# Two cross attentions rewritten from one iteration per batch to one running chain of tiles

**Profiler page.** One profiled execution on the slowest core, in us unless ns is written; L12 is line 12 of the kernel. 1 busy time (PEld: TensorE's weight loads), 2 busy tenths in 40 slices (PEclk: granted clock), 3 DMA queues, 4 the chain that ended last, 5 costly groups with the idle time before them and its releaser, 6 DMA issues.

```text
span 2912.7 us, 56163 instructions
## 1 busy us (share of the span) xinstructions
PE 2561.4 (88%) x16858; PEld 1746.8 (60%) x16858; DVE 2085.2 (72%) x2978; ACT 1666.9 (57%) x4971; POOL 1835.1 (63%) x979
## 2 busy tenths in 40 slices
PE   6887999999999998999898888788888888888898
PEld 5655766666766666677665666455555555555555
DVE  4454888888887889887888456566776776676644
ACT  3423766566666665666664213377777777777611
POOL 1133777788777887987777222487777777786400
PEclk9898999999999999999998999699999999999999
DMA  3001000000000000000000100000000000000000
GB/s 133 0 0 33 14 20 21 21 14 15 18 21 18 18 21 19 10 21 18 21 8 9 67 8 1 24 20 15 15 17 15 15 17 15 15 15 5 28 32 10
DMA packets 50823, 58.79 MB, mean 20 GB/s; under 512 B 4788, under 2 KB 48248, under 8 KB 49656
## 3 DMA queue, kind: packets, MB, share of 16 engines
q1 hardware_dynamic: 50680, 56.76, 6.5%
HBM read 55.83 MB, written 0.92 MB: 19 GB/s over the span
## 4 chain that ended last, share of the span: by engine, by line
PE 54%; DVE 21%; issue 12%; ACT 6%; POOL 5%; DVEq 1%; DMA 1%; SPq 0%; POOLq 0%; ACTq 0%
PE PS L700 8%; PE PS L633 6%; PE PS L635 5%; PE PS L634 5%; PE PS L737 5%; PE PS L517 4%; DVE big L1644 4%; DVE big L1672 3%; DVE big L1741 3%; PE PS L757 3%; DVE big L1660 3%; PE PS L1081 2%; DVE ssr L1632 2%; PE PS L691 2%; POOL rkr L2173 2%
## 5 line engine op out<-in xcount | busy, mean ns | idle before, releaser
L2173 POOL TENSOR_TENSOR rkr<-ssr,nhalf 125x16 f32<-125x16 f32 x192 | 651.0, 3404 | 208.4 <-DVE ssr L1724 205.1
L2152 POOL TENSOR_TENSOR rkr<-vek,nhalf 125x16 f32<-125x16 f32 x192 | 587.4, 3059 | 16.0
L633 PE MATMUL PS<-w_hi,c_hi 128*125 128x512 f32 x960 | 492.0, 512 | 14.2 <-issue 5.7
L1660 DVE TENSOR_TENSOR big<-big 125x896 f32<-125x896 f32 (+1 forms) x352 | 425.2, 1208 | 65.9 <-ACT big L1251 59.9
L1278 ACT ACTIVATE big<-big 125x896 f32<-125x896 f32 (+1 forms) x384 | 367.8, 958 | 147.1 <-POOL big L2166 122.2
L635 PE MATMUL PS<-w_hi,c_lo 128*125 128x512 f32 x960 | 387.7, 404 | 0.0
L634 PE MATMUL PS<-w_lo,c_hi 128*125 128x512 f32 x960 | 387.5, 404 | 0.0
L737 PE MATMUL PS<-big 125*128 125x448 f32 x768 | 339.8, 567 | 47.2 <-ACT big L1278 47.2
L1632 DVE TENSOR_REDUCE ssr<-big 125x4 f32<-125x512 f32 x448 | 295.4, 679 | 112.9 <-ACT big L1216 108.7
L2166 POOL TENSOR_TENSOR big<-big 125x672 f32<-125x672 f32 x192 | 345.2, 1800 | 17.9 <-ACT big L1288 17.9
L700 PE MATMUL PS<-big,keyT 128*125 (+2 forms) x768 | 338.5, 565 | 8.3 <-ACT big L1251 8.3
(11 more groups left out here) (247 smaller groups left out, 4606.0 us busy)
## 6 DMA issues: line engine op xcount, KB each, us to landing
big<-in_ctxT_dram SPq DMA_DIRECT2D x128, 187.5 KB, 2.4
big<-in_ctx_dram SPq DMA_DIRECT2D x64, 187.5 KB
big<-in_w_dram SPq DMA_DIRECT2D x1, 2560.0 KB, 9.3
big<-in_wq_x_dram SPq DMA_DIRECT2D x1, 2048.0 KB, 8.1
big<-in_wo_x_dram SPq DMA_DIRECT2D x1, 2048.0 KB, 17.3
big<-in_factors_dram SPq DMA_DIRECT2D x1, 2048.0 KB, 7.7
big<-in_w_dram SPq DMA_DIRECT2D x1, 1280.0 KB, 11.1
big<-in_wkT_x_dram SPq DMA_DIRECT2D x1, 1024.0 KB, 10.1
```

Source lines behind the costliest of these rows:

```text
L633: pe.matmul(out, l_hi, r_hi, start=True, stop=False)
L1660: dve.tensor_tensor(Mx[0:n_rows, :], Mx[0:n_rows, :], Sall[0:n_rows, t, :], ALU.max)\
L2152: pool.tensor_tensor(rkr[0:CR, t % 6, :], vek[0:CR, t % 2, :], nhalf[0:CR, 0:H], ALU.pow)\
L2173: pool.tensor_tensor(rkr[0:n_rows, t % 6, :], ssr[0:n_rows, t % 2, :], nhalf[0:n_rows, 0:H], ALU.pow)\
```

**Old kernel.**

| what | before |
|---|---|
| median of three executions | 2909.47 us |
| profiled execution, its own time | 2914.53 us |
| span of the profile | 2912.7 us |
| TensorE busy | 2561.4 us (88%) |
| VectorE busy | 2085.2 us (72%) |
| GpSimd busy | 1835.1 us (63%) |
| ScalarE busy | 1666.9 us (57%) |

**Computes.**

```python
def _L0_xattn_ref(hidden_states, encoder_hidden_states, Wq, Wk, Wv, Wo, gq, gk):   # 16 heads of 128
    q = (hidden_states @ Wq).reshape(B, Sq, H, D)
    k = (encoder_hidden_states @ Wk).reshape(B, Skv, H, D)
    v = (encoder_hidden_states @ Wv).reshape(B, Skv, H, D)
    q = rmsnorm(q, gq)
    k = rmsnorm(k, gk)
    scores = jnp.einsum('bqhd,bkhd->bhqk', q, k) * scale
    attn = jax.nn.softmax(scores, axis=-1)
    out = jnp.einsum('bhqk,bkhd->bqhd', attn, v)
    return out.reshape(B, Sq, H * D) @ Wo
```

**Change tried.** Each cross attention becomes one chain of 16 x 12 slots with a tail. In slot u each engine does its step for tile u minus a fixed lag, across the borders of the batches; the loop body holds four batches. The score tiles become a ring of 16: the old 12, and four more that lie in the value-output matrix (first cross attention), or in a mask, in the transposed rows and in the residual x (second one). The matrix and the residual are therefore written to memory ahead and read back behind. For five of twelve tiles the keys use two banks of PSUM and not four, since the other two then hold the spread maxima and sums. The queries run in one chain of 32 steps with the next row tile's normalisation inside.

```diff
+NORM_AT = {4 * j + 4: j + G for j in range(NT)}
+RING, GROUP = 16, 4
+SPLIT, KEY = 3, 6
+SCORE, TURN = KEY + 3, KEY + 15
+LESS, EXP, PV = TURN + 1, TURN + 2, TURN + 3
+SUMS_AT = PV + CT
+LAST = SUMS_AT + 3
+NARROW = range(3, 8)
...
+def tile_at(first, u, lag):
+    k = u - lag
+    if isinstance(first, int) and not 0 <= first * CT + k < B * CT:
+        return None
+    return (first + k // CT if k // CT else first), k % CT, k
+def batch_at(first, u, lag):
+    at = tile_at(first, u, lag)
+    return at[0] if at and at[1] == 0 else None
...
+def key_bank(t, n):
+    return n % 2 if t in NARROW else (0, 1, 6, 7)[n]
...
-        xT = sb("xT", [P, G, KC, R])
+        xT_all = sb("xT", [P, 2, G * KC * R])
+        xT = xT_all[:, 0, :].rearrange("p (g k r) -> p g k r", g=G, k=KC)
+        rel = xT_all[:, 1, XD:XD + S]
...
+        m_flat = mdiag[:, :, :].rearrange("p a q -> p (a q)")
+        v_flat = vo[:, :, :].rearrange("p h d -> p (h d)")
+        def score_tile(X, k):
+            n = k % RING
+            if n >= RING - CT:
+                return Sall[:, n - (RING - CT)]
+            if X == 0:
+                return v_flat[:, n * 2 * W:(n + 1) * 2 * W]
+            if n < 2:
+                return (m_flat, xT_all[:, :, :].rearrange("p a n -> p (a n)"))[n]
+            return x[:, :, :].rearrange("p j d -> p (j d)")[:, (n - 2) * 2 * W:(n - 1) * 2 * W]
...
+            wait(sp, act_vo, H // 2 - 1)
+            sp.dma_start(vo_out, vo[:, :, :].rearrange("p h d -> p (h d)")).then_inc(sp_vo, 16)
             wait(sp, pe_qt, 4 * NT - 1)
             context(0)
+            sp.wait_ge(sp_vo, 16)
+            wait(sp, dve_sum, (B - 1) * CT - 1)
+            sp.dma_start(vo[:, :, :].rearrange("p h d -> p (h d)"), vo_out).then_inc(sp_vo, 16)
...
+            sp.dma_start(x_out, x[0:R, :, :].rearrange("p j d -> p (j d)")).then_inc(sp_xs, 16)
             context(1)
+            sp.wait_ge(sp_xs, 16)
+            wait(sp, pe_pv, (2 * B - 1) * CT - 1)
+            sp.dma_start(x[0:R, :, :].rearrange("p j d -> p (j d)"), x_out).then_inc(sp_xs, 16)
...
                 for n in (0, 1) if half == 0 else (2, 3):
-                    squared_before(b, t, n)
-                    three_passes(PS[0:CR, KEY_BANKS[n], :], tile_of(t, CR), [w[:, n * 512:(n + 1) * 512] for w in (w_hi, w_lo)])\
+                    back, t1, n1 = chunk_ahead(t, n)
+                    if not isinstance(b, int) or b >= back:
+                        squared(b - back if back else b, t1, n1)
+                    if n == 2 and t == NARROW[-1] + 1:
+                        if not isinstance(b, int) or b >= 1:
+                            wait(pe, act_mb, b - 1)
+                        if not isinstance(b, int) or b >= 2:
+                            wait(pe, act_rz, b - 2)
+                    three_passes(PS[0:CR, key_bank(t, n), :], tile_of(t, CR), [w[:, n * 512:(n + 1) * 512] for w in (w_hi, w_lo)])\
                         .then_inc(pe_kp.sem, 1)
...
             def cross_attention(X):
-                def iteration(b, stage, before, sums, odd=0):
-                    u0 = X * B + b
-                    for u in range(CT + LAG):
-                        if stage and u < CT:
-                            if X == 0:
-                                keys(b, u, 0)
-                            else:
-                                keys_1(b, u)
-                        if before and PV <= u < CT + PV:
-                            if X == 0:
-                                weighted_context(X, b - 1, u - PV)
-                            else:
-                                weighted_values(b - 1, u - PV, not odd)
-                        if stage and X == 1 and 2 <= u < CT + 2:
-                            keys_1T(b, u - 2)
-                        if u == 0 and (before or sums):
-                            if X == 0:
-                                wait(pe, act_rz, u0 - 3)
-                            else:
-                                wait(pe, dve_zr, b - 3)
-                        if u == 0 and sums and X == 0:
-                            wait(pe, dve_mxr, (u0 if before else B) * CT - 1)
-                            sum_columns(u0 - 2)
-                        if u == 0 and before:
-                            maxima_T(X, u0 - 1)
-                        if u == 1 and before:
-                            if X == 0 and sums:
-                                wait(pe, dve_zcol, u0 - 2)
-                            to_all_partitions(X, mcol, (pe_mb, u0 - 1))
-                        if u == 2 and sums and X == 0:
-                            if before:
-                                wait(pe, act_mb, u0 - 1)
-                            to_all_partitions(X, zcol, (pe_zb, u0 - 2))
-                        if stage and X == 0 and u < CT:
-                            keys(b, u, 1)
-                        if u == LAG and X == 0 and stage and before:
-                            wait(pe, act_mb, u0 - 1)
-                        if u == LAG and X == 0 and stage and sums:
-                            wait(pe, act_rz, u0 - 2)
-                        if u >= LAG and stage:
-                            (scores, scores_1)[X](b, u - LAG)
-                        if u == LAG + 2 and sums and X == 1:
-                            sums_to_heads(b - 2)
-                iteration(0, True, False, False, 0)
-                iteration(1, True, True, False, 1)
-                if X == 0:
-                    with loop(pe, 2, B) as b:
-                        iteration(b, True, True, True)
-                else:
-                    with loop(pe, 1, B // 2) as i:
-                        iteration(2 * i, True, True, True, 0)
-                        iteration(2 * i + 1, True, True, True, 1)
-                iteration(B, False, True, True, 0)
-                iteration(B + 1, False, False, True, 1)
+                def slot(first, u):
+                    key, score, value = (tile_at(first, u, lag) for lag in (KEY, SCORE, PV))
+                    turn, spread, summed, shared = (batch_at(first, u, lag) for lag in (TURN, TURN + 1, SUMS_AT, SUMS_AT + 1))
+                    if key and X == 0:
+                        keys(key[0], key[1], 0)
+                    elif key:
+                        keys_1(key[0], key[1])
+                    if value:
+                        (weighted_context, weighted_values)[X](*value)
+                    if X == 1 and tile_at(first, u, KEY + 2):
+                        keys_1T(*tile_at(first, u, KEY + 2)[:2])
+                    if turn is not None:
+                        maxima_T(X, turn)
+                    if spread is not None:
+                        to_all_partitions(mcol, (pe_mb, X * B + spread))
+                    if X == 0 and summed is not None:
+                        sum_columns(summed)
+                    if X == 0 and shared is not None:
+                        to_all_partitions(zcol, (pe_zb, shared))
+                    if key and X == 0:
+                        keys(key[0], key[1], 1)
+                    if score and X == 0:
+                        scores(*score)
+                    elif score:
+                        scores_1(*score[:2])
+                    if X == 1 and shared is not None:
+                        sums_to_heads(shared)
+                for u in range(GROUP * CT):
+                    slot(0, u)
+                with loop(pe, 1, B // GROUP) as i:
+                    for u in range(GROUP * CT):
+                        slot(i * GROUP, u)
+                for u in range(LAST):
+                    slot(B, u)
...
+            def next_norm_T(j):
+                wait(pe, dve_xn, NT + j)
+                wait(pe, act_xT, NT + j - 1)
+                for k in range(KC):
+                    ins = pe.transpose(PS[:, 0, k * R:(k + 1) * R], xn[0:R, j % G, k * P:(k + 1) * P], ident[0:R, 0:R])
+                ins.then_inc(pe_xT.sem, 1)
+            for u in range(4 * NT + 3):
+                if u in NORM_AT and NORM_AT[u] < NT:
+                    next_norm_T(NORM_AT[u])
+                if u < 4 * NT:
+                    query_chunk(u)
+                if 2 <= u < 4 * NT + 2:
+                    query_T(u - 2)
+                if u >= 3:
+                    query_on_context(u - 3)
...
-            def scores(b, t):
+            def scores(b, t, k):
                 K = b * CT + t
                 wait(dve, pool_rk, K)
                 wait(dve, pe_sx, K)
-                if not at_first(b):
-                    wait(dve, pe_pv, K - CT)
-                    wait(dve, dve_sum, K - CT)
-                dve.tensor_tensor(Sall[0:CR, t, :].rearrange("p (m h s) -> p m h s", m=2, h=HM),
+                if not (isinstance(b, int) and K < RING):
+                    wait(dve, pe_pv, K - RING)
+                    wait(dve, dve_sum, K - RING)
+                dve.tensor_tensor(score_tile(0, k)[0:CR].rearrange("p (m h s) -> p m h s", m=2, h=HM),
```

(223 more changed lines are left out.)

333 lines of the change are left out of this document (89 added, 244 removed).

**Forecast.** VectorE, with TensorE close behind, was taken to bound the first cross attention, TensorE's modelled 46 us the second. 96 + 81 + 24 - 12 = 189 us gained gave 2720 us, range 2655 to 2805.

**Effect.** The edit saved 7.6% of the run time.

The kernel after took 2687.12 us (median of four executions, 2682.43 to 2689.84) against 2910.13 us for the kernel before in the same comparison. The ratio is 0.9236, with a 95% interval of 0.9203 to 0.9269. That is 223 us less; 189 us had been forecast.

A forecast was written before the change was run, and what follows sets the result against it.

The forecast's parts named there:

- the terms of gain: First cross attention 96 us, second cross attention 81 us, chained queries 24 us; 201 us forecast.
- the losses: Saves and reloads of the value matrix and the residual, charged at 12 us.
- The border holds idling that a chain removes: First cross attention: border takes 22.0 us between score tiles, 16.3 more than a tile; chain removes its idling, not its work.
- The new periods, 74.5 and 47 us, for a gain of 96 and 81 us: Per batch, first cross attention falls 6.4 us from 80.9, second 5.4 us from 52.4, over 15 periods.
- VectorE bounds the first cross attention with 68.2 us of work, TensorE close behind: First cross attention: VectorE busy 68.2 us of a period and idle 12.7; its in-order work plus waits gives about 74.5 us.
- TensorE's modelled 46 us as the tighter bound of the second cross attention: Second cross attention: ScalarE and GpSimd work 39 us of 52.4, TensorE's modelled 46 us binds tighter; 47 us expected.
- The queries, 24 us: Query projection in one chain loses three joins, each with a gap like GpSimd's 14.75 us; some 8 us regained each.
- Parking the value matrix and the residual, 12 us: Saves and reloads of value matrix and residual lie mostly beside the starts and tails; charged as a 12 us loss.
- The strongest way to the other side, a ring too tight with 2930 us: One engine's stall runs through all four, periods stay 80.9 and 52.4 us, parking and two-bank waits give 2930; slower 0.06.
- A period read from first to last output, 80.9 and 52.4 us: Both cross attentions before: batch period from first and last copy of an output, over 15 periods.

**Why the prediction held, and which of its steps failed.**

Forecast were 2720 us with a range of 2655 to 2805; measured were 2687.12. The main cause of the gain is that the border between batches is gone from both cross attentions. With only the border put back into the kernel after (15 slots per batch in place of 12) the time rose from 2687.12 to 2816.48 us, so the border is 129 of the 223 us. A second cause was not foreseen: VectorE's half of the context split, moved one slot behind ScalarE's half, took 59 us off the kernel before when it was made alone (2912.87 to 2853.94 us). The chained queries are 31 us by the trace (135.6 to 105.0 us from first query to first key). These three are 219 us. A ring of 16 score places in place of 12 adds at most some 11 us, measured with the border in place and hardly clear of noise. The parts need not add up exactly, as they were measured in different kernels.

That the forecast came within 34 us is in part luck. By the traces the terms of gain came to 268 us where 201 were forecast, and the losses to some 35 us where 12 were; the two misses went opposite ways.

- **The border holds idling that a chain removes: right.** It was seen in the 22.0 us between two score tiles across a border, where a tile inside a batch takes 5.70. After, that step takes 9.0 us. With the border put back a batch takes 78.2 and 50.0 us from first to last output, without it 72.0 and 45.5.
- **The new periods, 74.5 and 47 us, for a gain of 96 and 81 us: mis-sized.** Measured were 72.0 and 45.5, a gain of 134 and 103 us. The border by itself gave 6.2 and 4.4 us a batch (5.1 and 3.9 in mid-stage), somewhat under the 6.4 and 5.4 forecast. The rest came from parts of the diff that had no term in the sum, the split's later slot above all: alone it took 30 us off the first cross attention and 40 off the second.
- **VectorE bounds the first cross attention with 68.2 us of work, TensorE close behind: failed as a floor.** In mid-stage VectorE was busy 84% of 83.3 us before, which is 70.2 us a batch, and 85% of 75.4 us after, which is 64.1, with the same instructions. Part of its busy time before was stretched instructions: the running maximum took 1340 ns on average before and 1092 in the kernel after, the sum of probabilities 1216 and 1088. And no engine is the limit alone: with 11.2 us of TensorE's work left out per batch the period fell from 72.0 to 70.6, with some 11 us of VectorE's left out to 68.6, with both to 64.9.
- **TensorE's modelled 46 us as the tighter bound of the second cross attention: failed as a floor.** The period became 45.5 us, under it. Like for like in mid-stage, TensorE's busy time per batch went from 47.9 of 54.6 us (0.877) to 45.1 of 47.7 (0.945), with the same matmuls. Whether TensorE is the limit there stays open, since no run took work from it in that stage. The Trainium skill's page "Perfetto Trace Analysis", in "Identifying the Most-Contended Engine", calls the busy share of matmuls a poor measure of how close TensorE is to its limit, because matmuls are pipelined. The trace of the first cross attention agrees: TensorE stood at 96.5% busy there, and taking a third of the key passes away bought 1.4 us of 72.0.
- **The queries, 24 us: right, slightly low.** The trace shows 31.
- **Parking the value matrix and the residual, 12 us: the wrong item.** From the last output of the first stage to the first of the second it now takes 369.9 us, 16.4 more than before. With the border put back and both still parked it took 355.0, so the parking is some 1.5 us of that, although the wait for the first context load behind the residual's store grew from 8.51 to 12.07 us. The chain's longer lead is the larger price, and the sum did not hold it: without a border it is 15 us at this joint, and in the first stage 18.5 us more from the first key to the first output (156.1 against 137.6; 136.0 with the border put back).
- **The strongest way to the other side, a ring too tight with 2930 us, did not happen.** One slot of slack was enough.
- **A period read from first to last output, 80.9 and 52.4 us, was a little short.** The last interval of a stage is faster (48.8 us in the first cross attention before); in mid-stage a batch took 83.3 and 54.6 us.

**What to carry to other kernels.**

Where a loop over batches has slots in which some engines have nothing to do, the step across the border, set against a step inside a batch, shows what a chain across batches may win; then price the work that only moves. Read a large diff also for instructions that change their place among the slots: a consumer put into the same slot as its producer on another engine cost 59 us here, for one line, and in the second cross attention the wait stood plainly in front of it. A floor made of an engine's busy time should first be cleaned of stretched instructions and of pipelined overlap, and a cut in its work tells whether it is the limit. The ends of a chain are a price of their own: here its longer lead took back some 33 us.

**What was not expected of the hardware.**

The granted clock fell at the border of the kernel before. TensorE idles 2.08 us there, after another wait of 1.18 us, and the score matmuls behind it follow each other at 0.38 us where it is 0.20 us inside a batch. A window and the timeline of the kernel before (the last two lines lie inside a batch):

```profile
815.00:823.00 8.00, 5.92 (x14) 3.92 (x14) 5.50 (x5) 1.86 (x2) 1.05 (x1) 0.57 0.05 12
```

```profile
813.51 0.47 PE L633 MATMUL PS<-q_hi,c_hi 128*125 128x448 f32 x1 [1.18 <-DVE big L1644]
...
817.09 3.35 PE L737 MATMUL PS<-big 125*128 125x448 f32 x4 [2.08 <-ACT big L1278]
819.56 1.25 PE L633 MATMUL PS<-q_hi,c_hi 128*125 128x448 f32 x1
820.61 0.57 PE L634 MATMUL PS<-q_lo,c_hi 128*125 128x448 f32 x1
820.99 0.57 PE L635 MATMUL PS<-q_hi,c_lo 128*125 128x448 f32 x1
...
869.53 0.37 PE L634 MATMUL PS<-q_lo,c_hi 128*125 128x448 f32 x1
869.73 0.37 PE L635 MATMUL PS<-q_hi,c_lo 128*125 128x448 f32 x1
```

A mean clock of 0.57 means that most of these 8 us ran at the lower of the two levels, 1.2 GHz of 2.4. The Trainium skill's page "TensorE: Matmul & The Clock Gate", in "What's actually happening", describes a gate that halves the clock of an idle TensorE; this trace agrees in the spacing of 0.38 against 0.20 us. With the border put back into the chain's code the clock was 1.00 from 620 to 1240 us, though TensorE was busy for only 579.40 of these 620 us; the border cost 129 us all the same, so those are not the clock's. With the split's move alone on the kernel before it was 0.98 in the first cross attention and 1.00 in the second, where it had been 0.96. So part of the 59 us of that move may be the clock; how much was not isolated.

Also unexpected: when one instruction of VectorE (the context split) changed its slot in the first cross attention, others changed their length. The running maximum got 18% shorter, 1340 to 1100 ns, and GpSimd's small addition 49%, 773 to 394 ns, while VectorE's part of lowering the scores got 59% longer, 487 to 775 ns. So in that run the stretch moved to other instructions and was not removed. The Trainium skill's page "GPSIMD Engine Reference", in "Specifications", says that GpSimd shares its interfaces to the on-chip memory SBUF with VectorE, and that they contend when VectorE reads two inputs there or works in a two-port mode. The rows fit that, as both of VectorE's instructions read two inputs from SBUF, but no run set one engine still to show it.
